# Two top-k experts stages rebuilt: bias in the matmul, logits twice, split passes, streaming matmuls in the waits

**Profiler page.** The page is one execution under the profiler, slowest core; times in us unless marked ns, Lnnn a source line. Parts: engine busy times, 40 slices in busy tenths (PEclk is TensorE's granted clock), DMA queues, the critical chain, the costliest instruction groups (busy, mean ns, idle before and its releaser), DMA issues. The chain is left out here.

```text
span 988.6 us, 15415 instructions
## 1 busy us (share of the span) xinstructions
PE 905.6 (92%) x6234; PEld 517.4 (52%) x6234; DVE 417.7 (42%) x715; ACT 446.4 (45%) x1491; POOL 230.8 (23%) x140
## 2 busy tenths in 40 slices
PE   7848888888989988899999999999999999999986
PEld 4416667667764444344444444445555544554543
DVE  4599999999966654600000000002005400302653
ACT  4667777777635443233333333333333333334542
POOL 3209999899820000110000000000000000000410
PEclk9968999999999997999999999999999999999887
DMA  3020000000000000200000000000000000000000
GB/s 80 15 51 1 1 1 2 1 1 1 1 1 6 2 24 11 80 1 1 1 1 1 1 1 2 1 1 1 1 1 1 1 1 1 1 1 2 1 24 11
DMA packets 10320, 8.30 MB, mean 8 GB/s; under 512 B 7346, under 2 KB 8610, under 8 KB 10152
## 3 DMA queue, kind: packets, MB, share of 16 engines
q1 hardware_dynamic: 10248, 7.31, 3.0%
HBM read 5.47 MB, written 0.26 MB: 6 GB/s over the span
## 5 line engine op out<-in xcount | busy, mean ns | idle before, releaser
L895 PE MATMUL L2p_z<-stream 128*128 128x512 bf16 x943 | 366.8, 390 | 0.0
L937 ACT ACTIVATE L2yx<-L2p_z 32x2 f32<-32x2 f32 x1024 | 165.3, 161 | 323.0 <-PE L2p_z L914 323.0
L914 PEld LDWEIGHTS L2p_z<-L2yx,L2v 64*32 64x32 f32 x2048 | 137.6, 104 | 224.7 <-ACT L2yx L937 218.5
L914 PE MATMUL L2p_z<-L2yx,L2v 64*32 64x2 f32 x2048 | 225.5, 178 | 1.0 <-PEq L811 0.9
L776 POOL TENSOR_TENSOR hc<-hs,cb 128x1024 f32<-128x1024 f32 x64 | 149.7, 2360 | 11.6 <-DVE hs L723 11.5
L562 PEld LDWEIGHTS p_y<-ident,hc 128*128 128x128 f32 x1024 | 125.1, 193 | 10.3 <-POOL hc L776 1.1
L1602 DVE COPY xn<-L2yx 32x512 f32<-32x512 f32 (+1 forms) x2 | 0.8, 384 | 302.7 <-ACT L2yx L937 302.7
L562 PE MATMUL p_y<-ident,hc 128*128 128x128 f32 x1024 | 125.7, 277 | 0.0
L1602 POOL COPY xn<-L2yx 32x128 f32<-32x128 f32 x1 | 0.3, 284 | 484.0 <-SPq L1945 484.0
L723 DVE TENSOR_TENSOR_SCAN hs<-d_a,p_bb 128x1024 f32<-128x1024 f32 x48 | 109.8, 2287 | 6.6 <-ACT d_a L659 0.5
L895 PEld LDWEIGHTS L2p_z<-stream 128*128 128x128 bf16 x943 | 90.1, 96 | 15.1
(11 more groups left out here) (513 smaller groups left out, 883.0 us busy)
## 6 DMA issues: line engine op xcount, KB each, us to landing
y_l<-in_pick SPq DMA_DIRECT2D x1, 768.0 KB
b_parts<-part SPq DMA_DIRECT2D x6, 128.0 KB, 2.3
c_parts<-part SPq DMA_DIRECT2D x6, 128.0 KB, 2.3
pos<-in_pos SPq DMA_DIRECT2D x1, 512.0 KB, 3.6
ao<-in_at_o SPq DMA_DIRECT2D x1, 512.0 KB, 4.1
L1w<-in_L_w SPq DMA_DIRECT2D x1, 297.0 KB
L3w<-in_L_w SPq DMA_DIRECT2D x1, 297.0 KB
x_tok<-in_x SPq DMA_DIRECT2D x2, 128.0 KB, 3.0
```

The lines of the kernel that those rows point to most:

```text
L895: pe.matmul(p_z[:, 1, 0:each], stream[:, 0:128], stream[:, 0:each], start=True, stop=True)
L914: pe.matmul(p_step[:, t % 2], v[:, 0:C], yx[:, NB * t:NB * (t + 1)], start=True, stop=True).then_inc(s("preact"), 1)
L937: act.activation(yx[0:C, NB * (t + 1):NB * (t + 2)], p_step[:, t % 2], ACT.Sigmoid).then_inc(s("state"), 1)
```

**Starting point.**

| | us |
|---|---|
| median of 3 runs | 990.17 (988.23 to 991.03) |
| the profiled execution's own time | 990.42 |
| span in the profile | 988.6 |
| PE busy | 905.6 (92%), 6234 matmuls |
| ACT busy | 446.4 (45%) |
| DVE busy | 417.7 (42%) |
| POOL busy | 230.8 (23%) |
| granted TensorE clock, mean | 0.962 of full speed |
| experts stage L1, from its first instruction to the next stage | 364.87 to 391.27: 26.4 |
| experts stage L3, the same | 958.26 to 982.98: 24.7 |

**Computes.**

```python
def _L1_ffn_ref(x, gate_w, gate_b, weight1, weight2):     # L3 the same
    B, S, D, E, H, O, K = (128, 512, 32, 16, 128, 32, 8)
    Bn, Sn, Dn = x.shape                                   # 2, 1024, 32 here
    logits = jnp.einsum('bsd,ed->bse', x, gate_w) + gate_b
    probs = jax.nn.softmax(logits, axis=1)                 # over the tokens
    vals, idx = jax.lax.top_k(probs.transpose(0, 2, 1), K) # 8 tokens per expert
    topv = vals.transpose(0, 2, 1)
    topi = idx.transpose(0, 2, 1)
    flat_idx = topi.reshape(Bn, K * E)
    gathered = jnp.take_along_axis(x, flat_idx[:, :, None], axis=1)
    gathered = gathered.reshape(Bn, K, E, Dn)
    pooled = jnp.einsum('bked,bke->bed', gathered, topv)
    ones = jnp.ones((E, Bn, 1), dtype=x.dtype)
    h = jnp.concatenate([pooled.transpose(1, 0, 2), ones], axis=-1)
    h = jax.nn.gelu(jnp.einsum('ebd,edh->ebh', h, weight1), approximate=False)
    h = jnp.concatenate([h, ones], axis=-1)
    out = jnp.einsum('ebh,eho->ebo', h, weight2)
    out = out.transpose(1, 0, 2)
    weighted = jnp.einsum('beo,bke->bkeo', out, topv).reshape(Bn, K * E, O)
    outputs = jnp.zeros((Bn, Sn, O), dtype=x.dtype)
    return outputs.at[jnp.arange(Bn)[:, None], flat_idx].add(weighted)
```

**Change tried.** The gate bias becomes a 65th row of the gate weights, against a row of ones under xn (xn_one), so the bias pass of ScalarE and one load go. The logits are computed twice: one copy in p_l for VectorE, one in p_m for ScalarE's exp. The maxima are taken by halves and then of the 16 left. wt is no longer divided by the sum of exps: the transposes become matmuls with an identity scaled by the reciprocal (shares), and outb is scaled by it. Transposes, copies and the pooled matmuls run by halves; of the pooled copies ScalarE takes one batch. The tables of Exp and Gelu are asked for by two small activations (warm). Streaming matmuls are put into more of TensorE's waits: 13, 1, 3, 2, 1, 2, 4 where 24 and 4 stood. The diff is whole:

```diff
@@ -82,7 +82,8 @@
         eps6 = sb("eps6", [128, 1])
         eps5 = sb("eps5", [128, 1])
         x = sb("x", [R, T])
-        xn = sb("xn", [R, T])
+        xn_one = sb("xn_one", [R + 1, T])
+        xn = xn_one[0:R]
         xn_tok = sb("xn_tok", [128, T // 128, R])
         ln_sq = sb("ln_sq", [128, 2, 4 * R])
         ln_stat = sb("ln_stat", [128, 2, 4, 4 * NB])
@@ -208,6 +209,7 @@
 
                 @block.vector
                 def _(dve):
+                    dve.memset(xn_one[R:R + 1], 1.0)
                     dve.wait_ge(sig["x_turned"], 1)
                     dve.tensor_copy(x[:], p_x[:])
 
@@ -781,6 +783,7 @@
     ctx, sig, sb, ps, chain, unchain, Norm = (loc[k] for k in ("ctx", "sig", "sb", "ps", "chain", "unchain", "Norm"))
     keep_streaming, stream = loc["keep_streaming"], loc["stream"]
     x, xn, ident, eps5, eps6, ones64, xn_tok = (loc[k] for k in ("x", "xn", "ident", "eps5", "eps6", "ones64", "xn_tok"))
+    xn_one = loc["xn_one"]
     ln_sq = loc["ln_sq"]
 
     def halves():
@@ -1221,25 +1224,26 @@
 
     def experts(tag, use):
 
-        per_use = {"load": 112, "logits": 2, "biased_logits": 2, "spread": 2}
+        per_use = {"load": 96, "logits": 4, "weights": 2, "w_turned": 2, "w_tok": 2, "pool_read": 2, "spread": 2}
         s = lambda name: sig["moe_" + name]
         at = lambda name, n: (s(name), use * per_use.get(name, 1) + n)
         G = NB * E
         NTG = T // 128
         with ExitStack() as st:
-            gate = sb(tag + "gate", [R, G], stack=st)
-            gate_b = sb(tag + "gate_b", [G, 1], stack=st)
+            gate = sb(tag + "gate", [R + 1, G], stack=st)
             TRIOS = (E + 2) // 3
             w1 = sb(tag + "w1", [3 * C + 3, TRIOS, HID], stack=st)
             w2 = sb(tag + "w2", [HID, E, C], stack=st)
             b2 = sb(tag + "b2", [C, E], stack=st)
             own = sb(tag + "own", [G, NB], stack=st)
-            lg = sb(tag + "lg", [G, T], stack=st)
             pr = sb(tag + "pr", [G, T], stack=st)
             left = sb(tag + "left", [G, T], stack=st)
             wt = sb(tag + "wt", [G, T], stack=st)
+            top2 = sb(tag + "top2", [G, 2, 8], stack=st)
             top = sb(tag + "top", [G, 8], stack=st)
             small = sb(tag + "small", [G, 4], stack=st)
+            warm = sb(tag + "warm", [128, 2], stack=st)
+            shares = sb(tag + "shares", [G, G], stack=st)
             wt_tok = sb(tag + "wt_tok", [128, NTG, G], stack=st)
 
             pooled = sb(tag + "pooled", [3 * C + 3, TRIOS, 3 * NB], stack=st)
@@ -1249,19 +1253,21 @@
             p_a = ps(tag + "p_a", [128, T], stack=st)
             p_b = ps(tag + "p_b", [128, T], stack=st)
             p_l2 = ps(tag + "p_l", [128, 2, BANK], stack=st)
-            p_l = [p_l2[h * G:(h + 1) * G, h] for h in range(2)]
             p_t = ps(tag + "p_t", [128, 2, BANK], stack=st)
             norm = Norm(p_a, p_b, eps5)
 
+            p_l = p_l2[0:G].rearrange("p h n -> p (h n)")
+            p_m = p_a[0:G]
             p_pool, p_e, p_r = p_a[0:R, 0:G], p_b[0:C, BANK:BANK + G], p_a[0:G, BANK:BANK + C]
             p_x = [p_l2[h * R:(h + 1) * R, h] for h in range(2)]
+            PER = NTG // 2
             with nc.Block() as block:
                 @block.sync
                 def _(sp):
-                    for t, n in ((gate, tag + "_gate"), (gate_b, tag + "_gate_b"), (w1, tag + "_w1"), (w2, tag + "_w2"), (b2, tag + "_b2"), (own, "own")):
+                    for t, n in ((gate, tag + "_gate"), (w1, tag + "_w1"), (w2, tag + "_w2"), (b2, tag + "_b2"), (own, "own")):
                         sp.dma_start(t[:], io[n]).then_inc(s("load"), 16)
                     sp.dma_start(pooled[3 * C:], io["own_one"]).then_inc(s("load"), 16)
-                    sp.wait_ge(*at("load", 112))
+                    sp.wait_ge(*at("load", 96))
 
                 @block.gpsimd
                 def _(pool):
@@ -1269,44 +1275,62 @@
 
                 @block.tensor
                 def _(pe):
+                    fill = lambda n: keep_streaming(pe, norm.dump, n)
                     norm.pe(pe, 11)
-                    pe.wait_ge(*at("load", 112))
+                    pe.wait_ge(*at("load", 96))
                     for h, c in halves():
                         norm.wait_out(pe, h)
-                        pe.matmul(p_l[h], gate[:], xn[:, c], start=True, stop=True).then_inc(s("logits"), 1)
-                    keep_streaming(pe, p_t[:, 0], 24)
-                    pe.wait_ge(*at("weights", 1))
-                    for j in range(NTG):
-                        last = pe.transpose(p_t[:, 1, j * G:(j + 1) * G], wt[:, j * 128:(j + 1) * 128], ident[0:G, 0:G])
-                    last.then_inc(s("w_turned"), 1)
-                    pe.wait_ge(*at("w_tok", 1))
-                    for j in range(NTG):
-                        last = pe.matmul(p_pool, xn_tok[:, j], wt_tok[:, j], start=(j == 0), stop=(j == NTG - 1))
+                        for dst in (p_l, p_m):
+                            pe.matmul(dst[:, c], gate[:], xn_one[:, c], start=True, stop=True).then_inc(s("logits"), 1)
+                    fill(13)
+                    for h in range(2):
+                        pe.wait_ge(*at("weights", h + 1))
+                        for j in range(PER):
+                            t = (PER * h + j) * 128
+                            last = pe.matmul(p_t[:, 1 - h, j * G:(j + 1) * G], wt[:, t:t + 128], shares[:], start=True, stop=True)
+                        last.then_inc(s("w_turned"), 1)
+                    fill(1)
+                    for h in range(2):
+                        pe.wait_ge(*at("w_tok", h + 1))
+                        for j in range(PER * h, PER * (h + 1)):
+                            last = pe.matmul(p_pool, xn_tok[:, j], wt_tok[:, j], start=(j == 0), stop=(j == NTG - 1))
                     last.then_inc(s("pooled"), 1)
-                    keep_streaming(pe, p_t[:, 0], 4)
-                    pe.wait_ge(*at("pool_read", 1))
+                    fill(3)
+                    pe.wait_ge(*at("pool_read", 2))
                     for t in range(TRIOS):
                         last = pe.matmul(p_t[:, 0, 6 * t:6 * t + 6], w1[:, t], pooled[:, t], start=True, stop=True)
                     last.then_inc(s("hidden"), 1)
+                    fill(2)
                     pe.wait_ge(*at("gelu", 1))
                     for e in range(E):
                         last = pe.matmul(p_e[:, 2 * e:2 * e + 2], w2[:, e], hid[:, 2 * e:2 * e + 2], start=True, stop=True)
                     last.then_inc(s("expert_out"), 1)
+                    fill(1)
                     pe.wait_ge(*at("biased", 1))
                     pe.transpose(p_r, outs[:].rearrange("p b e -> p (b e)"), ident[0:C, 0:C]).then_inc(s("out_turned"), 1)
+                    fill(2)
                     pe.wait_ge(*at("outb", 1))
                     for h, c in halves():
                         pe.matmul(p_x[h], outb[:].rearrange("p b c -> p (b c)"), wt[:, c], start=True, stop=True).then_inc(s("spread"), 1)
+                    fill(4)
+
+                def take_pooled(b, copy):
+                    for k in range(3):
+                        n = (E - k + 2) // 3
+                        ins = copy(pooled[k * C:(k + 1) * C, 0:n, 2 * k + b], p_pool[b * C:(b + 1) * C, b * E + k:b * E + k + 3 * (n - 1) + 1:3])
+                    ins.then_inc(s("pool_read"), 1)
 
                 @block.scalar
                 def _(act):
                     norm.act(act)
-                    act.wait_ge(*at("load", 112))
-                    for h, c in halves():
-                        act.wait_ge(*at("logits", h + 1))
-                        act.activation(lg[:, c], p_l[h], ACT.Identity, bias=gate_b[:, 0:1]).then_inc(s("biased_logits"), 1)
+                    act.activation(warm[:, 0:1], eps5[:], ACT.Exp)
+                    act.wait_ge(*at("logits", 4))
                     act.wait_ge(*at("neg_max", 1))
-                    act.activation(pr[:], lg[:], ACT.Exp, bias=small[:, 0:1], accum_out=small[:, 1:2]).then_inc(s("exp"), 1)
+                    act.activation(pr[:], p_m, ACT.Exp, bias=small[:, 0:1], accum_out=small[:, 1:2]).then_inc(s("exp"), 1)
+                    act.activation(warm[:, 1:2], eps5[:], ACT.Gelu)
+                    act.wait_ge(*at("pooled", 1))
+                    act.wait_ge(*at("zeros", 1))
+                    take_pooled(1, act.copy)
                     act.wait_ge(*at("hidden", 1))
                     act.activation(hid[:], p_t[:, 0, 0:G], ACT.Gelu).then_inc(s("gelu"), 1)
 
@@ -1314,32 +1338,33 @@
                 def _(dve):
                     link = chain(dve, "dve")
                     norm.dve(dve)
-                    dve.wait_ge(*at("biased_logits", 2))
-                    link(dve.max(top[:], lg[:]))
+                    for h, c in halves():
+                        dve.wait_ge(*at("logits", 2 * h + 1))
+                        link(dve.max(top2[:, h], p_l[:, c]))
```

(27 more changed lines are left out.)

**Estimate beforehand.** The prediction took one serial chain of small steps to bound the experts stages. It summed 7.4 us in L1 and 5.5 in L3 to 12.9, took off about 0.8, and forecast 978 us, range 973.5 to 983.5.

**After the run.** The kernel needs nearly the same time, 0.4% less.

| | before | after |
|---|---|---|
| median, us | 989.60 (988.23 to 996.02, 20 runs) | 984.63 (982.74 to 991.18, 20 runs) |
| span in the profile, us | 988.6 | 983.3 |
| granted clock, mean | 0.962 | 0.968 |
| stage L1, to the next stage | 26.40 | 23.39 |
| stage L3, to the next stage | 24.72 | 23.30 |

The ratio is 0.996, with a 95% interval of 0.9948 to 0.9972: faster by 4 to 5 us, clear of the noise though only half a per cent. About 12 us had been forecast. Of the 20 runs after the change 16 took 982.7 to 985.7 us; the other four took 989.9 to 991.2 us, at a mean granted clock of 0.960 to 0.966 where the 16 had 0.967 to 0.971. The profiled execution is one of the 16. The two spans differ by 5.3 us: 3.0 in stage L1, 1.4 in L3, and 0.9 outside them (0.5 ahead of L1, 0.4 between the two), which the change doesn't touch.

What follows compares the result with a forecast made beforehand.

Steps and rivals of the forecast that it cites:

- the 0.8 us that the forecast had set aside: Both stages: about 0.8 us taken off the summed gain for streaming that runs past its wait and clock drops that stay.
- the first logits: Front half, start of logits: one load fewer, about 0.6 us, but only about 0.4 since the copy of xn ends later.
- no division pass, half of the product off the path: Front half, each stage: the division pass goes, 0.74 us, and half of the product, 0.6 us.
- the pooled inputs were copied 0.5 us faster by two engines: Front half, each stage: the six pooled copies, 1.02 us, run on two engines, gaining about 0.4 us.
- the maximum of the first half runs under the logits of the second: Front half, each stage: half of the maximum leaves the chain, saving 0.6 us.
- the two bias passes go: Front half, each stage: two bias passes of ScalarE go, about 0.7 us each.
- passes of 0.43 us only in a stretch at half clock: Strongest counter-case: logits and streaming at clock 0.50 run past the weights; at 6.5 us a stage, 991 us or more.
- the split transposes and copies overlap: Front half, turn of the weights: transposes and copies split into halves overlap, gaining about 0.3 us a stage.
- streaming in the waits returns the clock to the spread and to the transposes behind it: Back half, both stages: held clock returns about 1.0 us at the spread and about 0.4 at the transposes behind.
- the 1.9 us of L1's products: Back half of L1: streaming in the waits holds the clock, gaining 1.2 us in hidden and 0.7 in expert products.

**Why 12 us were forecast and 4 to 5 came.**

The forecast was 978 us, the kernel took 984.63 where it had taken 989.60. The direction was right, the size was out by more than half. The main cause: the change pays back much of what it saves in the chain, in fp32 passes of TensorE that the forecast did not price. The four passes of logits, which had run two at a time in 1.05 us, became eight one after the other in 3.5 us, and the turn of the weights to token-major went from 8 passes in 0.68 us to 16 in 1.97. Also, the full clock at the end of the stages, which was counted as a gain, did not come. Over both stages the three steps below fell short of what was booked by about 3.5, 2.6 and 3.0 us. Against them stand the 0.8 us that the forecast had set aside and gains that it had not booked: the first logits 0.7 us earlier than reckoned, and 0.9 us outside the two stages, whose cause stays open.

**What the measured gain is made of.** By the traces (span 988.6 to 983.3 us) stage L1 got 3.0 us shorter and L3 1.4. In both, exp to the first turn of the weights fell by 1.1 and 1.3 us (no division pass, half of the product off the path), the first logits came 0.9 and 0.6 us earlier, and the pooled inputs were copied 0.5 us faster by two engines; against that the turn to token-major got 1.0 us longer. The rest of L1, 1.7 us, is that its clock didn't fall before the hidden products, which then took 1.50 us instead of 2.69, and the expert products 1.17 instead of 1.87. The prediction had expected these terms about as they came, except the turn and the first logits: for these it had booked only 0.4 us a stage, up to the end of the copy of xn, but the first half of the logits needs only the first half of that copy (logits from 959.49 in L3, copy until 959.72).

**Step that failed first: the maximum of the first half runs under the logits of the second, and the two bias passes go, with nothing booked for the logits themselves.** About 2 us a stage was booked as saved; logits to exp went from 3.99 to 4.00 us in L1 and from 4.16 to 4.03 in L3. In the kernel before, the two halves of the logits were written to different PSUM partitions and ran side by side: four fp32 passes in 1.05 us. After the change both halves, and both copies, go to partitions 0 to 31, and eight passes of 0.43 us follow each other for 3.5 us at full clock. In L1 the second maximum started 2.84 us after the first logits, where the bias pass had started after 1.15: 1.7 us, as much as the bias pass and the halved maximum gave. With the second copy moved to partitions 32 to 63, and nothing else changed, the eight passes took 1.84 us and logits to exp 3.15, with the 65 rows of the gate weights still there. So the failed term is the extra logits, put at nothing: the prediction feared passes of 0.43 us only in a stretch at half clock, but they took 0.43 us each at full clock, and it never asked which partitions they wrote. The Trainium skill, "TensorEngine Tiling (Array Packing)", section "Tiling Modes", says that tiles are tied to SBUF and PSUM partitions and that different tiles can load weights and multiply in parallel; by that rule the halves lose their overlap when they share partitions, and the trace agrees: copies on separate partitions started 0.01 us apart, on the same ones 0.86 us apart.

**Second: the split transposes and copies overlap, 0.3 us a stage.** They were no longer transposes: dividing by matmul makes each of the eight blocks two fp32 passes, 16 in 1.97 us against 8 in 0.68. The stretch grew from 1.20 to 2.22 us. With transposes back in their place, and the division left out, it was 1.22 us in both stages and the kernel took 982.42 us. So 1.0 us a stage was lost where 0.3 was to be won, and the division pass of 0.74 us that the matmuls replaced was cheaper than they are.

**Third: streaming in the waits returns the clock to the spread and to the transposes behind it, 1.4 us a stage.** In the traces spread to next stage took 3.7 us before and 4.0 after in L1, 3.7 and 3.6 in L3: the clock still fell at the spread (0.56 over it in L1), and the transposes behind L1 took 1.09 us before and after. The four streaming matmuls behind it, at the half clock, ended after the last addition and held the stage open for 0.4 us; without them the kernel took 983.93 us (a difference within the noise) and the last addition was followed by the next stage as soon as before the change. The size of the clock's price was right, though: with five more streaming matmuls a stage among the small products, the clock stayed at 1.00 and the spread's first addition came after 1.1 us instead of 1.9 and 1.55. The mean granted clock was 0.973 or more in eight of that kernel's ten runs, and never above 0.971 in the changed kernel's twenty. (Three stages in the traces of other edits, without the five, also came through the spread in 1.1 us, so the fall there doesn't come every time.) But these five cost 1.5 us a stage, and the total, 985.75 us, shows no gain. The allowance of 0.8 us in all for streaming that runs past its wait and for clock drops was mis-sized: at the end of the stages alone all of the 2.8 us booked for both failed to come.

**Right for the wrong reason: the 1.9 us of L1's products.** They came (1.7), but not from the streaming put into the late waits. With that streaming as it was before the change (four matmuls behind the pooled products, none later), the products of L1 still ran at full clock in the trace, hidden products to spread took 3.94 us in both stages instead of 4.14, the kernel took 984.57 us, and the mean granted clock of its eight runs was 0.968 to 0.971. So the fall went away through what was changed ahead of the hidden products. What there did it is argued rather than shown. In L1 before, TensorE stood idle for 1.22 us before the turn, and the clock fell behind the pooled products that followed, as these stretches of the kernel before show (busy times, then the clock):

```profile
377.10:378.30 1.20, 0.00 (x1) 0.00 (x0) 1.13 (x2) 0.19 (x1) 0.00 (x0) 1.00 0.00 0
...
380.50:381.00 0.50, 0.50 (x5) 0.24 (x4) 0.31 (x2) 0.00 (x0) 0.00 (x0) 1.00 0.00 0
381.00:381.40 0.40, 0.40 (x3) 0.10 (x1) 0.36 (x4) 0.00 (x0) 0.00 (x0) 0.60 0.00 0
```

With the logits shortened by moved partitions alone, it stood idle for 0.70 us before the turn, and the clock fell behind or within the pooled products in both stages of the trace; all ten runs took 989.6 us or more. After the change there is no such gap. But with the gap closed by 17 streaming matmuls the clock still fell in one stage of two in the trace, and the eight runs lie between 980.3 and 990.4 us. So a wait seems to make the fall likelier; whether it comes also changes from one execution to the next, and in that trace the stage where it fell there took 26.0 us and the other 22.0. What was not tried is the kernel before with its wait in L1 closed.

The Trainium skill, "TensorE: Matmul & The Clock Gate", section "What's actually happening", says that the clock is set by how busy the matmul engine has been recently. The traces agree in part: two of the falls followed a wait of TensorE, of 1.22 and 0.70 us, but ahead of the fall in L1 with 17 streaming matmuls the PE column showed 2.00 of 2.00 us and, from 0.3 us later, 1.00 of 1.00 us busy, with passes of 32 columns. The busy share in that column does not foretell the fall.

**What to carry to other kernels.**

Before moving an fp32 matmul to other output partitions, or replacing a transpose by a matmul, count passes and ask which of them run side by side now: a record of four passes in 1.05 us can hide an overlap that the edit takes away. A saving in a wait must be taken together with the streaming that fills it: 0.85 us won ahead of a fixed run of 13 streaming matmuls was followed by 2.7 us lost behind it, and four more of them brought the kernel from 990.71 to 985.06 us. And streaming behind the last product of a stage has to be shorter than what the other engines still do there: here it held the stage open for 0.4 us.

**What the runs showed that was not expected.**

- One fp32 pass of 512 columns at full clock takes 0.43 us, twice the 0.22 us at which the streaming matmuls in bf16 follow each other; on separate output partitions two such passes run together (0.01 us apart).
- The small products (12 and 32 passes of 6 and 2 columns) fill the PE column of the profile, and still the clock falls behind them; five wide matmuls among them kept it at 1.00 in the traced execution.
- One and the same kernel, that with the moved copy and 17 streaming matmuls, had runs at 980.3, 985 and 990.4 us: steps of about 5 us, about what one fall of the clock in a stage costs (4 us in the trace). The changed kernel has two levels too, 16 runs at 982.7 to 985.7 us and four at 989.9 to 991.2; none of the four slower ones was traced.
